# Attention on one core: the fourth maximum matmul of a step written behind the probability matmuls

## The edit

In every step the fourth slot is written behind `pv` and no longer in front of it. The fifth slot of steps 3 and 11 still comes last. VectorE's and ScalarE's programs, the banks and the amounts of work are the same.

```diff
                     score(g, par, s, 1, first)
-                    slots(2)
+                    slots(1)
                     if s > 0:
                         pv(g, par, s - 1, first)
                     elif not first:
                         pv(g - 1, 1 - par, 15)
+                    slots(1)
                     if s % 8 == 3:
                         slots(1)
```

## The computation

```python
scores = jnp.einsum('bhqd,bhkd->bhqk', q, k) / np.sqrt(HEAD_DIM)
attn = jax.nn.softmax(scores, axis=-1)
out = jnp.einsum('bhqk,bhkd->bhqd', attn, v)
```

## Where the time went without the edit

| | before |
|---|---|
| median of three runs | 786.6 us |
| profiled execution: its own time, span | 785.64 us, 784.1 us |
| TensorE matmul busy | 696.5 us (89%) |
| VectorE busy | 514.0 us (66%) |
| ScalarE busy | 347.5 us (44%) |
| 512 reductions (L819): busy, idle before them, the part of that released by L1201 | 319.1, 70.8, 66.2 us |
| 512 maximum matmuls (L1201): busy, idle before them, the part of that released by L819 | 181.8, 36.0, 31.0 us |
| 256 exponentials (L625): busy, idle before them, all of it released by L1226 | 248.0, 121.4 us |
| chain that ended last, share of the span: L1201, L819, L1240, L1226 | 13%, 12%, 16%, 7% |
| stretch from 260 to 420 us: busy TensorE, VectorE, ScalarE | 145.61, 137.89, 105.99 of 160 us |

### Its profile

One profiled execution on the slowest core, in us unless ns is written; L12 is line 12 of the kernel. 1 busy time (PEld: TensorE's weight loads), 2 busy tenths in 40 slices (PEclk: granted clock), 3 DMA queues, 4 the chain that ended last, 5 costly groups with the idle time before them and its releaser, 6 DMA issues.

```text
span 784.1 us, 11131 instructions
## 1 busy us (share of the span) xinstructions
PE 696.5 (89%) x3168; PEld 323.4 (41%) x3169; DVE 514.0 (66%) x1018; ACT 347.5 (44%) x440; POOL 115.8 (15%) x118
## 2 busy tenths in 40 slices
PE   4899997989999999999989998997699999999993
PEld 2443363333333333333333333232464456666641
DVE  4476668688888888888888888138833144444335
ACT  2511002476666666666666666931520013333311
POOL 2005004100100101001010010006404300000054
PEclk9999668699999999999999999999869999999997
DMA  8645121712111522115221450123212334445255
GB/s 327 254 122 145 28 54 41 256 42 69 34 61 53 209 69 66 39 40 208 69 68 54 137 208 29 30 93 162 110 45 113 128 93 147 145 139 161 94 162 186
DMA packets 38763, 88.03 MB, mean 112 GB/s; under 512 B 9488, under 2 KB 10128, under 8 KB 37072
## 3 DMA queue, kind: packets, MB, share of 16 engines
q1 hardware_dynamic: 28080, 52.55, 21.4%
q0 software_dynamic: 6192, 27.00, 9.8%
q10 hardware_dynamic: 4464, 8.13, 2.8%
HBM read 55.28 MB, written 32.11 MB: 111 GB/s over the span
## 4 chain that ended last, share of the span: by engine, by line
PE 70%; DVE 17%; issue 5%; DMA 3%; POOL 3%; ACT 2%; DVEq 0%; POOLq 0%; SPq 0%; ACTq 0%
PE ps L1071 26%; PE ps L1240 16%; PE ps L1201 13%; DVE mxh L819 12%; PE ps L1226 7%; PE ps L1402 3%; PE ps L1376 2%; POOL wgu_sb L542 2%; PE ps L1396 1%; DVE tmp L915 1%; ACT rx L625 1%; DMA r<-inv_d 1%; DMA wgu_sb<-moe_d,pos 1%; PE ps L1097 1%; DVE r L752 0%
## 5 line engine op out<-in xcount | busy, mean ns | idle before, releaser
L819 DVE TENSOR_REDUCE mxh<-ps 128x1 f32<-128x512 f32 x512 | 319.1, 684 | 70.8 <-PE ps L1201 66.2
L625 ACT ACTIVATE rx<-ps 128x1024 f32<-128x1024 f32 x256 | 248.0, 1022 | 121.4 <-PE ps L1226 121.4
L1201 PE MATMUL ps<-k_ring,q_ring 48*128 48x512 f32 x512 | 181.8, 446 | 36.0 <-DVE mxh L819 31.0
L1240 PE MATMUL ps<-rx,r 128*32 128x512 f32 x1024 | 139.0, 615 | 0.8 <-ACT rx L625 0.7
L1201 PEld LDWEIGHTS ps<-k_ring,q_ring 48*128 48x128 f32 x512 | 78.1, 190 | 123.5 <-DVE mxh L819 111.2
L1226 PE MATMUL ps<-q_ring,k_ring 50*128 50x512 f32 x512 | 124.6, 460 | 3.0 <-issue 1.6
L1071 PE MATMUL ps<-r,sgu_sb 128*128 128x512 f32 x208 | 97.4, 629 | 2.0 <-ACT r L652 2.0
L1226 PEld LDWEIGHTS ps<-q_ring,k_ring 50*128 50x128 f32 x512 | 53.2, 189 | 106.4 <-ACT rx L625 91.2
L486 POOL TENSOR_TENSOR r<-r (+1 forms) x16 | 20.3, 1270 | 356.3 <-DMA r<-inv_d 356.3
L1014 DVE TENSOR_SCALAR r<-ps,mcol 128x128 f32<-128x128 f32 x124 | 42.3, 404 | 32.9 <-PE ps L1376 32.9
L1071 PEld LDWEIGHTS ps<-r,sgu_sb 128*128 128x128 f32 x208 | 41.4, 202 | 53.0 <-issue 50.6
(11 more groups left out here) (164 smaller groups left out, 495.7 us busy)
## 6 DMA issues: line engine op xcount, KB each, us to landing
r<-rows_d SPq DMA_DIRECT2D x31, 256.0 KB, 2.9
moe_d<-r ACTq DMA_DIRECT2D x31, 256.0 KB, 2.1
rows_d<-c_bc POOLq DMA_DIRECT2D x3, 2560.0 KB, 10.8
wgu_sb<-in_wmod SPq DMA_DIRECT2D x1, 4096.0 KB, 22.9
q_parts_d<-wgu_sb SPq DMA_DIRECT2D x16, 256.0 KB, 3.2
q_ring<-q_parts_d SPq DMA_DIRECT2D x32, 128.0 KB, 2.6
o_d<-r SPq DMA_DIRECT2D x16, 256.0 KB, 2.4
r<-in_wd SPq DMA_DIRECT2D x1, 4096.0 KB, 13.6
```

What stands on the lines that cost most here:

```text
L625: nc.scalar.activation(probs[:, (2 * s + i) % 4, :], ps[:, 2 * i:2 * i + 2, :].rearrange("p b n -> p (b n)"), ACT.Exp, scale=DH ** -0.5).t ...
L819: V.reduce_max(mxh[:, half, at:at + 1], bank, AX).then_inc(max_read, 1)
L1201: T.matmul(bank, q_ring[rows_, par, half, i, t * P:(t + 1) * P], k_ring[rows_, par, kh * HALF:(kh + 1) * HALF], start=True, stop=True)\
L1240: last = T.matmul(ps[32 * hd:32 * hd + 32, 4, :], vg[:, par, kt, :], probs[:, (2 * s + hd % 2) % 4, (hd // 2) * HALF:(hd // 2 + 1) * HALF] ...
```

## On the chip

The kernel now needs 3.4% less time.

The changed kernel takes 759.38 us (median of four runs, 754.58 to 762.62) against 786.68 us for the kernel before (four runs, 781.39 to 789.25). The ratio is 0.9656, with a 95% interval from 0.9581 to 0.9731: 3.4% less time. The profiled execution took 762.62 us, with a span of 761.1 us.

The account below looks back on a forecast made before the run. A loop of waits between TensorE and VectorE, neither full, was taken to bound the ordinary step. Saving 0.24 us in about 87 steps gives 21 us, less 1 or 2: 786.6 - 20, about 767 us, range 756 to 777.

Parts of the forecast that it names:

- a shorter loop between TensorE and VectorE: Ordinary attention step: the two engines wait for each other in a 2.93 us loop; the change saves 0.24 us a step.
- 1.00 + 1.27 + 0.42 = 2.69 us: New ordinary step: probability matmuls to late matmul, to the dependent matmul released, to the next probability matmuls.
- The steps with a fifth slot: Two five-slot steps of each group: no gain, since they have the new loop already.
- The steps with a transpose: Two transpose steps of each group: no gain, since the transpose now waits longer for the maximum's split.
- The last group: End of the attention: only its first 20 slots exist, so it adds 3 gaining steps to 7 x 12.
- the count of 87 steps: Attention steps expected to gain: about 7 x 12 + 3 = 87, worth 21 us.
- ScalarE's slack: Every attention step: ScalarE has slack, so exponentials starting 0.24 us later against the scores' old place cost nothing.
- The feared other side: Late matmul's reduction queues behind earlier ones: 0.24 us lost in 87 steps, about 808 us; chance of slower 0.04.
- Taking back 1 or 2 us for reciprocals and the split: On a fuller VectorE, reciprocals and the maximum's split may take back 1 or 2 us of the gain.

## Review

### Why the prediction was right

**The main cause** is a shorter loop between TensorE and VectorE. Before, the fourth matmul of a step waited for the reduction of the first, and between that wait and the next first matmul stood the probability matmuls and two score matmuls: 2.94 us a step. With the fourth matmul behind the probability matmuls, its bank is filled before the scores are issued, the scores overlap with its reduction, and the third matmul of the next step waits for it: 2.70 us. One leg of the loop shrank, from the probability matmuls to the matmul that fills the bank (1.33 to 0.99 us), since the two score matmuls left it; another grew a little, from that matmul to the one that reuses the bank (1.18 to 1.29). Over 84 steps that is 84 x 0.235 = 19.7 us, and all 111 middle steps together are 19.3 us shorter in the traces. Two runs on the changed kernel isolate the loop. Halving the reduction of the moved matmul (256 of its 512 keys, 424 in place of 680 ns) brought the step to 2.44 us and the kernel to 733.58 us, while halving the second slot's reduction, the same saving of vector work, left the step at 2.70 and the kernel at 759.65.

**The size of the step.** The forecast was 1.00 + 1.27 + 0.42 = 2.69 us, read from the one place of the old kernel where a maximum matmul stood behind the probability matmuls already. The trace shows 2.70, with VectorE idle 0.21 to 0.23 us ahead of the reduction as in that place.

**Where no gain was expected.** The steps with a fifth slot were said to have this loop already: 3.29 us before, 3.30 after. The steps with a transpose were said to gain nothing, since the transpose would wait longer for the maximum's split: 3.46 and 3.14 before, 3.44 and 3.13 after, with TensorE's idle time ahead of the transpose matmuls up from 0.6 to 4.0 us (13 and 12 of them, in 300 and 280 us of attention). The last group stopped gaining where its slots end, and its last distance with slots grew from 2.70 to 3.29 us, since it now holds five maximum matmuls in place of four. So the count of 87 steps was nearly right.

**ScalarE's slack.** The exponentials were expected to start a matmul later against the scores, harmlessly. They start 0.86 us after the first matmul of the block in place of 0.62, and ScalarE still idles 0.78 us in a step.

**The feared other side**, that the reduction of the late matmul queues behind earlier ones and each step gets 0.24 us longer (about 808 us), did not come about: VectorE sits idle for 0.21 to 0.23 us just ahead of that reduction.

**What was mis-sized.** The forecast of 767 us stood 7.6 above the measured 759.38, which lies within the range of 756 to 777. Taking back 1 or 2 us for reciprocals and the split was wrong by itself: the steps with a reciprocal are 2.70 us long, and those with the split no longer than before. A term was missing, at the start of the attention, where TensorE's granted clock is 0.50 (1.2 GHz). The first four steps take 16.66 us before and 12.89 after, 3.8 us less, of which two ordinary steps explain 0.5; the other 3.3 go with a clock that rises sooner. So in the traces the loop gave 19.3 + 0.5 = 19.8 us, close to the 20 of the forecast, and the clock's share came on top by luck, as nothing in the forecast provided for it. Granted clock by stretches of 2 us, first before (stretch and its length, busy time of TensorE's matmuls, its weight loads, VectorE, ScalarE and GpSimd, then the clock, DMA share, GB/s):

```profile
136.00:138.00 2.00, 2.00 (x9) 1.23 (x6) 2.00 (x4) 1.34 (x3) 1.93 (x3) 0.50 0.00 0
138.00:140.00 2.00, 2.00 (x9) 0.20 (x8) 1.42 (x3) 0.76 (x1) 1.99 (x5) 0.50 0.50 119
...
148.00:150.00 2.00, 2.00 (x10) 0.51 (x4) 0.59 (x1) 0.00 (x0) 0.00 (x0) 0.50 1.02 422
150.00:152.00 2.00, 1.91 (x9) 1.03 (x5) 1.73 (x3) 1.30 (x2) 0.00 (x0) 0.77 1.03 424
```

and after:

```profile
134.00:136.00 2.00, 2.00 (x11) 0.80 (x12) 2.00 (x4) 1.84 (x2) 1.93 (x5) 0.50 0.04 8
136.00:138.00 2.00, 2.00 (x12) 0.83 (x6) 0.32 (x2) 0.10 (x1) 1.98 (x3) 0.50 0.87 250
138.00:140.00 2.00, 2.00 (x14) 0.54 (x10) 2.00 (x4) 1.77 (x2) 0.00 (x0) 0.99 1.06 406
```

Up to the rise matmuls fill these stretches in both (2.00 of 2.00 us). The two profiled kernels with the old order (this one and the one with its first reduction halved) stay at 1.2 GHz until about 151 and 144 us and need 16.66 and 15.60 us for the first four steps; the four with the new order are at 2.4 GHz from 136 to 138 us on and need 12.02 to 12.89. That goes with the order of the matmuls, but why the clock rises sooner was not isolated. The medians differ by 27.3 us and the two traces by 23.0; the last few microseconds lie within the spread of the runs (754.58 to 762.62) and can't be assigned; the changed kernel with only the score matmuls swapped, whose steps are the same, came out at 0.9689 of the kernel before.

### What to carry to other kernels

When two engines hand a few buffers round, add up the loop through one buffer: issue, work on it, release, and what stands in program order until the next fill. If neither engine is full, order the producer's stream so that the fill that closes the loop comes ahead of work that needs none of these buffers (here the score matmuls, which so left the loop). Look in the old kernel for an odd step that has the new order already: here the step with a fifth slot gave the new step's length before anything was built. To find which of several equal operations is in the loop, shorten one at a time: only the one in the loop shortens the ordinary step.

### What the runs showed of the hardware

A single matmul of 512 columns between the probability matmuls and the scores delayed the exponential by 0.24 us (0.86 in place of 0.62 us from the first matmul of the block), and as much with the two score matmuls of each pair swapped. From the last maximum matmul of a step to the probability matmuls 0.42 us passed (402.23 to 402.65 in the kernel before), while a maximum pair and the score pair behind it start 0.23 us apart (401.05 and 401.28 there). Ahead of the first weight load of the probability matmuls its unit idles for 0.24 us there, and in the changed kernel the trace names no engine as releaser in 116 of these waits (28.3 of 32.7 us). The Trainium skill ("TensorEngine Tiling (Array Packing)", Key Properties) says that a change of the tiling mode drains TensorE. The row fits that, since the probability matmuls use tiles of 32 columns and the maxima 128, but no run here isolated it.

Halving VectorE's reduction from 512 to 256 columns saved 0.256 us of 0.680, so a fixed 0.17 us or so stays in each (an estimate, by a straight line through both).
